# Softplus bound moved to ScalarE, the state's way to the residual moved from TensorE to block transposes, transfers and GpSimd

## What was changed

- Softplus: VectorE's bound on the exponential (`cap`) goes. ScalarE computes relu(17 - dl - dl_b) and then exp(17 - that), so one more pass for each of the four groups, and the logarithm follows on ScalarE itself.
- s: the eight TensorE transposes of a batch go. VectorE transposes s in 32x32 blocks (`transpose_s`), the SP queue issues 16 transfers (`move_s`), after those of x and before the load of x for step t+3, and GpSimd adds the result to the residual rows (`add_s`).
- VectorE's last addition of a batch stands at the start of the next step, before the statistics of x1.
- The low part of normalised x is taken by GpSimd, its high part by ScalarE in one pass for both halves.
- z's high and low parts share the buffers of s's, and the second phase has three slots for them where there were four. The first load of x is one transfer, and the second load is issued after the weight B.

The diff, cut to its core:

```diff
@@ -120,10 +121,11 @@
         s_lo = sb("s_lo", [P, CD, L], F32R)
+        s_blk = sb("s_blk", [P, 4 * TT * CD * 32])
+        s_tok = sb("s_tok", [P, 4, TT * CD * 32])
         gate = sb("gate", [P, CD, L])
         z_buf = sb("z_buf", [P, CD, L])
-        z_hi = sb("z_hi", [P, CD, L], F32R)
-        z_lo = sb("z_lo", [P, CD, L], F32R)
+        z_hi, z_lo = s_hi, s_lo
         x1 = sb("x1", [P, 2, TT, XW])
@@ -161,8 +163,8 @@
         NV = len(xc)
-        q_hi = [xs_hi[:, 0, :, :], xs_hi[:, 1, :, :], s_hi, z_hi]
-        q_lo = [xs_lo[:, 0, :, :], xs_lo[:, 1, :, :], s_lo, z_lo]
+        q_hi = [xs_hi[:, 0, :, :], xs_hi[:, 1, :, :], s_hi]
+        q_lo = [xs_lo[:, 0, :, :], xs_lo[:, 1, :, :], s_lo]
         NQ = len(q_hi)
@@ -298,13 +301,24 @@
-            for g in range(4):
-                sp.dma_start(x_in[32 * g:32 * g + 32, 0, :, :], x_plain[0, 32 * g:32 * g + 32]).then_inc(d_x[0], 16)
+            sp.dma_start(x_in[:, 0, :, :], x_plain[0]).then_inc(d_x[0], 16)
+            def move_s(n):
+
+                if absent(n):
+                    return
+                sp.wait_ge(v_sT, n + 1)
+                wait(sp, g_res, CD * n)
+                groups = s_blk[:, :].rearrange("p (g f) -> p g f", g=4)
+                for g in range(4):
+                    for j in range(4):
+                        sp.dma_start(s_tok[32 * g:32 * g + 32, j, :], groups[32 * j:32 * j + 32, g, :]).then_inc(d_sT, 16)
+
             w_dram = {"w1": w1T, "dl": dlT, "A": AT, "B": BT, "C": CT, "D": DT, "w2": w2T, "w3": w3T}
                     sp.dma_start(cols[:, :], columns).then_inc(d_cols, 16)
+                if name == "B":
                     load_x(1, 1)
@@ -341,6 +355,7 @@
                     move_x(t + 1, 1 - u)
+                move_s(t - 2)
                 if not absent(t + 3):
@@ -349,7 +364,7 @@
                     load_x1(0)
-                    sp.wait_ge(v_xnlo, CD * B)
+                    sp.wait_ge(g_xnlo, B - 1)
                     load_x1(1)
@@ -419,7 +434,10 @@
                 if m == 0:
-                    pe.wait_ge(v_xnlo, CD * n + CD)
+                    if first(n):
+                        pe.wait_ge(v_xnlo_0, 1)
+                    else:
+                        pe.wait_ge(g_xnlo, n)
                 if not absent(n - 2):
@@ -465,18 +483,11 @@
                     return
-                if half == 0:
-                    pe.wait_ge(a_s, CD * n + CD)
                 if absent(n + 2):
-                for e in range(2):
-                    for k in range(CD):
-                        pe.matmul(mb[:, half, e * D + k * P:e * D + (k + 1) * P],
-                                  s_buf[:, k, (2 * half + e) * P:(2 * half + e + 1) * P], ident[:, :],
-                                  is_transpose=True, start=(e == 0 and k == 0), stop=True, skip_group_check=True)
                 for k in range(CD):
@@ -485,8 +496,9 @@
                         for z, w in ((z_hi, w_hi), (z_hi, w_lo), (z_lo, w_hi)):
-                            done = pe.matmul(acc, z[:, k, tok], w["w3"][:, k, :], start=False, stop=True,
-                                             skip_group_check=True)
+                            done = pe.matmul(acc, z[:, k, tok], w["w3"][:, k, :], start=(k == 0 and e == 0 and w is w_hi
+                                                                                          and z is z_hi),
+                                             stop=True, skip_group_check=True)
                 done.then_inc(p_mix, 1)
@@ -586,19 +598,29 @@
+            def below_bound(n, j):
+
+                if absent(n):
+                    return
+                if first(n):
+                    act.wait_ge(v_wlo, 2)
+                    act.wait_ge(v_spb, 2)
+                act.wait_ge(p_dl, HD * n + j + 1)
+                act.activation(softp[:, j % 2, :], hb[:, 3 * (j % 2), :], ACT.Relu, scale=-1.0,
+                               bias=sp_b[:, j:j + 1]).then_inc(a_relu, 1)
+
             def exp_u(n, j):
                     return
-                if isinstance(n, int) and n == 0:
-                    act.wait_ge(v_wlo, 2)
-                act.wait_ge(p_dl, HD * n + j + 1)
-                act.activation(softp[:, j % 2, :], hb[:, 3 * (j % 2), :], ACT.Exp, bias=col("dl_b", j)).then_inc(a_exp, 1)
+                act.wait_ge(a_relu, HD * n + j + 1)
+                act.activation(softp[:, j % 2, :], softp[:, j % 2, :], ACT.Exp, scale=-1.0,
+                               bias=sp_b[:, HD:HD + 1]).then_inc(a_exp, 1)
                     return
-                act.wait_ge(v_cap, HD * n + j + 1)
+                act.wait_ge(a_exp, HD * n + j + 1)
                 act.activation(softp[:, j % 2, :], softp[:, j % 2, :], ACT.Ln, bias=1.0).then_inc(a_ln, 1)
@@ -619,21 +641,23 @@
                 act.wait_ge(g_xnorm, n + 1)
-                wait(act, v_xnlo, CD * n)
+                if isinstance(n, int) and n == 1:
+                    act.wait_ge(v_xnlo_0, 1)
+                wait(act, g_xnlo, n - 1)
                 for i in range(TT):
-            def xn_hi_of(n, r, c):
+            def xn_hi_of(n, r):
                 if absent(n):
                 if first(n):
-                    act.wait_ge(p_xT, CD * n + c + 1)
+                    act.wait_ge(p_xT, CD)
                 else:
                 wait(act, p_w1, CD * n)
-                act.activation(xn_hi[:, c, :], mb[:, c, :] if first(n) else xnT[:, c, :], ACT.Copy).then_inc(a_xnhi, 1)
+                act.activation(xn_hi[:, :, :], mb[:, :, :] if first(n) else xnT, ACT.Copy).then_inc(a_xnhi, 1)
@@ -667,6 +691,8 @@
                 wait(act, p_mix, 2 * n)
+                if not hi:
+                    wait(act, v_sT, n)
                 out_, done = (s_hi, a_shi) if hi else (s_buf, a_s)
@@ -680,6 +706,7 @@
                 act.wait_ge(v_z, CD * n + m + 1)
+                act.wait_ge(p_gate, CD * n + CD)
                 act.activation(z_hi[:, m, :], z_buf[:, m, :], ACT.Copy).then_inc(a_zhi, 1)
@@ -734,15 +761,16 @@
             def step(t, u):
+                below_bound(t - 1, 0)
+                hidden_hi(t - 2, u, 3)
                 exp_u(t - 1, 0)
-                xn_hi_of(t, u, 0)
+                xn_hi_of(t, u)
                 ln_1p(t - 1, 0)
-                exp_u(t - 1, 1)
-                hidden_hi(t - 2, u, 3)
-                xn_hi_of(t, u, 1)
+                below_bound(t - 1, 1)
                 if first(t):
                     split_hi_of("B")
+                exp_u(t - 1, 1)
                 ln_1p(t - 1, 1)
@@ -751,12 +779,14 @@
                 decay(t - 1, 0)
-                exp_u(t - 1, 2)
+                below_bound(t - 1, 2)
                 ssm_out(t - 2, 1, False)
                 ssm_out(t - 2, 1, True)
-                exp_u(t - 1, 3)
+                exp_u(t - 1, 2)
+                below_bound(t - 1, 3)
                 decay(t - 1, 1)
                 ln_1p(t - 1, 2)
+                exp_u(t - 1, 3)
                 ln_1p(t - 1, 3)
@@ -826,6 +856,10 @@
             x_aggregate(0)
+            dve.memset(sp_b[:, HD:HD + 1], SP_BOUND).then_inc(v_spb, 1)
+            dve.wait_ge(d_cols, 16)
+            dve.tensor_scalar(sp_b[:, 0:HD], cols[:, col_at["dl_b"]:col_at["dl_b"] + HD], -1.0, SP_BOUND,
+                              ALU.mult, ALU.add).then_inc(v_spb, 1)
@@ -862,14 +896,6 @@
-            def cap(n, j):
-
-                if absent(n):
-                    return
-                q = HD * n + j
-                dve.wait_ge(a_exp, q + 1)
-                dve.tensor_scalar(softp[:, j % 2, :], softp[:, j % 2, :], EXP_CAP, None, ALU.min).then_inc(v_cap, 1)
-
             def delta_of(n, j):
@@ -937,11 +963,9 @@
-            def xn_lo_of(n, c):
-                if absent(n):
-                    return
-                dve.wait_ge(a_xnhi, CD * n + c + 1)
-                dve.tensor_tensor(xn_lo[:, c, :], mb[:, c, :] if first(n) else xnT[:, c, :], raw_f32(xn_hi[:, c, :]), ALU.subtract).then_inc(v_xnlo, 1)
+            def xn_lo_first():
+                dve.wait_ge(a_xnhi, 1)
+                dve.tensor_tensor(xn_lo[:, :, :], mb[:, :, :], raw_f32(xn_hi[:, :, :]), ALU.subtract).then_inc(v_xnlo_0, 1)
@@ -950,6 +974,15 @@
                 dve.transpose(blocks, xn[:, :, :].rearrange("p i (j a) -> p j i a", j=2 * TT)).then_inc(v_xT, 1)
+
+            def transpose_s(n):
+
+                if absent(n):
+                    return
+                dve.wait_ge(a_s, CD * n + CD)
+                wait(dve, d_sT, 2 * P * n)
+                blocks = s_blk[:, :].rearrange("p (g i c a) -> p c i g a", g=4, i=TT, c=CD)
+                dve.transpose(blocks, s_buf[:, :, :].rearrange("p c (i g a) -> p c i g a", i=TT, g=4)).then_inc(v_sT, 1)
@@ -986,7 +1019,7 @@
                 if half == 0:
-                    dve.wait_ge(d_res, 16 * n + 16)
+                    dve.wait_ge(g_res, CD * n + CD)
                     wait(dve, d_store[r], nth(n - 2, r, 2))
@@ -1013,20 +1046,20 @@
             def step(t, u):
+                x_aggregate(t + 1)
```

(60 more changed lines are left out.)

## What the kernel has to compute

```python
u = silu(depthwise_conv3(layernorm(x) @ w1T) + conv_b)
delta = softplus(u @ dlT + dl_b)                    # 512 hidden channels
A_bar = exp(-delta * (u @ AT + A_b))
h = cumsum((u @ BT + B_b) * cumprod(A_bar))         # along the tokens
s = h @ CT + C_b + u @ DT + D_b                     # the state's output, "s" below
z = s * silu(s @ w2T)
x1 = x + s + z @ w3T
y = layernorm(x1) * ln_gamma + ln_beta
g = max(abs(y))                                     # over all sequences
out = x1 + clip(y * 128 / g, -127.99999, 127.99999) @ w_q * (g * beta / 128)
```

## Where the time went without the edit

| what | value |
|---|---|
| time, median of 3 runs | 1298.25 us (1298.09 to 1300.81) |
| the profiled execution's own time / its span | 1298.69 us / 1296.9 us |
| TensorE matmul busy | 1215.7 us, 94% |
| VectorE busy | 1254.2 us, 97% |
| ScalarE busy | 937.3 us, 72% |
| GpSimd busy | 540.6 us, 42% |
| DMA engines, mean busy share | 26.0% |

### Profiler output for the unedited kernel

The page is one execution under the profiler, slowest core; times in us unless marked ns, Lnnn a source line. Parts: engine busy times, 40 slices in busy tenths (PEclk is TensorE's granted clock), DMA queues, the critical chain, the costliest instruction groups (busy, mean ns, idle before and its releaser), DMA issues. The chain is left out here.

```text
span 1296.9 us, 20059 instructions
## 1 busy us (share of the span) xinstructions
PE 1215.7 (94%) x6029; PEld 1012.5 (78%) x6029; DVE 1254.2 (97%) x2031; ACT 937.3 (72%) x1560; POOL 540.6 (42%) x520
## 2 busy tenths in 40 slices
PE   3899999999999999999999999999999999967776
PEld 2688888888888888888888888888888888757775
DVE  6989999999999999999999999999999999979998
ACT  5667777777777777777777777777777776657884
POOL 1234434434443444334433434444444433326666
PEclk8899999999999999999999999999999999988999
DMA  6212122222212222212112212212222111134884
GB/s 174 70 33 66 50 62 62 62 61 62 65 49 65 65 65 65 65 50 63 53 60 62 61 62 61 64 53 61 65 65 65 49 46 53 39 125 160 281 261 162
DMA packets 103718, 102.47 MB, mean 79 GB/s; under 512 B 12288, under 2 KB 95232, under 8 KB 103680
## 3 DMA queue, kind: packets, MB, share of 16 engines
q1 hardware_dynamic: 103680, 102.02, 26.0%
HBM read 53.09 MB, written 32.63 MB: 66 GB/s over the span
## 5 line engine op out<-in xcount | busy, mean ns | idle before, releaser
L1201 POOL TENSOR_TENSOR h_lo<-temps,h_hi 128x512 fp32r<-128x512 f32 x128 | 216.5, 1701 | 229.1 <-ACT h_hi L616 229.1
L1209 POOL TENSOR_TENSOR z_lo<-z_buf,z_hi 128x512 fp32r<-128x512 f32 x64 | 82.0, 1300 | 226.9 <-ACT z_hi L683 226.9
L896 DVE TENSOR_TENSOR_SCAN temps<-temps 128x512 f32<-128x512 f32 x128 | 165.7, 1295 | 0.1
L916 DVE TENSOR_TENSOR_SCAN temps<-temps 128x512 f32<-128x512 f32 x128 | 154.8, 1209 | 0.0
L608 ACT ACTIVATE temps<-temps 128x512 f32<-128x512 f32 x128 | 80.6, 630 | 62.3 <-DVE temps L896 59.4
L602 ACT ACTIVATE temps<-temps 128x512 f32<-128x512 f32 x128 | 77.0, 627 | 63.9 <-DVE temps L871 63.7
L384 PE MATMUL hidden_banks<-xs_hi,dl_hi 128*128 128x512 f32 x256 | 102.2, 399 | 12.6 <-DVE xs_lo L972 11.0
L1187 POOL TENSOR_SCALAR x_tmp<-x_mv 128x4 f32<-128x4 f32 x32 | 27.4, 856 | 201.0 <-DVE x_mv L1012 201.0
L450 PE MATMUL misc_banks<-h_hi,C_hi 128*128 128x512 f32 x256 | 103.5, 404 | 5.5 <-POOL h_lo L1201 5.5
L616 ACT ACTIVATE h_hi<-temps 128x512 fp32r<-128x512 f32 x128 | 77.0, 624 | 36.3 <-DVE temps L916 36.3
L386 PE MATMUL hidden_banks<-xs_hi,dl_lo 128*128 128x512 f32 x256 | 102.2, 399 | 0.0
(11 more groups left out here) (205 smaller groups left out, 3820.8 us busy)
## 6 DMA issues: line engine op xcount, KB each, us to landing
x_in<-x SPq DMA_DIRECT2D x128, 128.0 KB, 2.6
x_res<-x SPq DMA_DIRECT2D x32, 512.0 KB, 3.5
xn<-x_in SPq DMA_DIRECT2D x496, 32.0 KB, 1.9
x_scratch<-x SPq DMA_DIRECT2D x30, 516.0 KB, 2.7
temps<-x_scratch SPq DMA_DIRECT2D x12, 516.0 KB, 4.9
out<-temps SPq DMA_DIRECT2D x12, 512.0 KB, 4.0
out<-x SPq DMA_DIRECT2D x6, 512.0 KB, 3.2
runs<-x_scratch SPq DMA_DIRECT2D x4, 516.0 KB, 4.5
```

Source lines behind the costliest of these rows:

```text
L896: dve.tensor_tensor_scan(out=cumul[:, j % 2, :], data0=delta[:, j % 2, :], data1=delta[:, j % 2, :], initial=0.0, op0=ALU.add, op1=ALU.byp ...
L916: dve.tensor_tensor_scan(out=hsum[:, j % 2, :], data0=gated[:, j % 2, :], data1=gated[:, j % 2, :], initial=0.0, op0=ALU.add, op1=ALU.bypa ...
L1201: pool.tensor_tensor(h_lo[:, r, j, :], hsum[:, j % 2, :], h_hi[:, r, j, :].bitcast(F32), ALU.subtract).then_inc(g_hlo, 1)
L1209: pool.tensor_tensor(z_lo[:, m, :], z_buf[:, m, :], z_hi[:, m, :].bitcast(F32), ALU.subtract).then_inc(g_zlo, 1)
```

## On the chip

Slower: a run takes 15.3% more time than it did.

| | before | after |
|---|---|---|
| time, median | 1298.8 us (1298.09 to 1300.81) | 1497.75 us (1496.27 to 1499.92) |
| ratio | | 1.1526, 95% interval 1.1513 to 1.1539 |
| span of the profiled execution | 1296.9 us | 1494.5 us |
| one repeated step | 34.66 us | 41.04 us, mean of four from 518.37 to 682.54 us |
| TensorE / VectorE busy | 94% / 97% | 84% / 80% |

The account below looks back on a forecast made before the run. It took a loop through the DMA queue as the bound: 28.3 us before the state transfers plus 10.2 for them, 38.5 us a step, 3.9 more than now, over 29 steps 113 us: 1411 us, range 1285 to 1428.

Parts of the forecast that it names:

- the direction: Whole kernel: slower than before, at a chance of 0.74, against 0.20 for faster and 0.06 for the same.
- By engine work alone the step would be 34.0 us, TensorE's.: One repeated step: TensorE loses transposes worth 0.7 us, VectorE about 2 us net, leaving 34.0 us.
- The change closes a loop through the DMA queue.: Repeated step: VectorE's early addition waits for GpSimd's sum, which waits for state transfers queued behind x's; 38.5 us a step.
- The price of a state transfer: SP queue: 0.64 us for each of 16 state transfers, adding 10.2; at 0.44 us the step is 35.3 us.
- The higher case: SP queue: state transfers at 0.64 us each, for a step of 38.5 us and a time of 1411 us.
- the term for VectorE's stretch from the addition to the end of the transpose of x: VectorE's list, x1's statistics to the end of x's transpose: 15.1 us before, about 13.6 us after the change.
- The ends should change by a few microseconds only.: Outside the repeated steps: only a few microseconds of change, with the growth of 113 us put on 29 steps.
- The other terms: Loop: 10.2 us to issue x's transfers, 1.9 to the last landing, 2.6 for GpSimd's additions, 10.2 for state transfers.

## Afterwards

### Why the direction was right and the size was not

The main cause of the 199 us is the state's new way to the residual. It closes a loop once a step: VectorE's addition, VectorE's list up to the transpose of x, 16 transfers of x, 16 of the state, GpSimd's sum, the next addition. In the changed kernel one turn takes 40.92 us by the trace, where a step took 34.66 us before. With that way alone undone the kernel took 1343.5 us in place of 1497.75, so it makes 154 us. With 8 of the 16 state transfers it took 1368.8 us. With all of them, but issued ahead of those of x, it took 1402.1 us (one run each). Of the other 45 us, 39 went when one instruction of VectorE's list that the change had put later went back to its place as well (last point below). The direction and the loop were forecast; the size, 1411 us, was not.

Point by point:

- "By engine work alone the step would be 34.0 us, TensorE's." No run measured that floor with the state's path in place. The removal of work did happen: VectorE's busy time fell from 1254.2 to 1201.9 us, and the step grew all the same.
- "The change closes a loop through the DMA queue." Right, link by link. The Trainium skill, Perfetto Trace Analysis, section What "DMA-bound" means, counts the sequencer that issues the transfers among the things that can bind, and takes a track of solid DMA slices as the sign. The trace agrees in part: the queue issues for 20.4 us without a break, from 656.77 to 677.19 us, but it issues for only 23 us of a step of 41. What bound was the issue time inside a loop, with the engines for the transfers 23% busy.
- The price of a state transfer. The forecast left open whether it costs 0.64 us, as the other transfers within SBUF, or 0.44 us or less. It is 0.63 us (10.07 us for 16). The higher case was the right one, and by it the forecast said 38.5 us a step.
- The step that failed: the term for VectorE's stretch from the addition to the end of the transpose of x was 13.6 us; it measured 16.4 us. It had been summed as if all inputs were there. Of the 2.8 us, 2.25 are one wait. The loop made TensorE wait 4.4 us; after that the granted clock was 0.50, the products that yield s ran 0.43 us apart and not 0.24, and VectorE then waited 2.25 us for s inside the stretch. With TensorE kept busy by 20 throwaway products a step the clock stayed at 1.00, that wait was 0.32 us, the stretch 14.5 us and the kernel took 1456.7 us. So 41 of the 87 us of the miss come from the low clock. The rest of the stretch, 14.5 us where 13.6 were put, is 0.9 us a step or some 25 us over 28 steps, by my estimate. The Trainium skill, TensorE: Matmul & The Clock Gate, section What's actually happening, has the clock at 1.2 or 2.4 GHz by how busy the engine has lately been; the two levels are what this trace shows.
- A second step failed: "The ends should change by a few microseconds only." The forecast multiplied by 29 steps, and the trace has 28 that grew, by 6.4 us each (34.6 to 41.0), 179 us. The ends grew by 18 us besides: 10.3 us ahead of the first store of x1 and 8.0 us behind the last. With the state's path undone the part behind the last store is no longer than before; what in it costs the 8 us was not isolated.
- The other terms were nearly right. The issue of all 32 transfers took 20.4 us as forecast, and the next addition came 0.2 us after the sum. The sum on GpSimd started 1.3 us after the last issue where 1.9 us were put: the 1.9 us run from the issue of a transfer to its landing, and the 0.6 us of its own issue were already in the 20.4.
- What the forecast did not look for: a second limit below the loop. The change also moved the second low part of s behind the two passes for the running extremes and the transpose of x, 3.4 us of VectorE's list. In a kernel whose TensorE is full, TensorE then waits 1.4 us a step ahead of the gate product. With the state's path undone and nothing else, 45 us of loss remained; with this one instruction back at its place as well the kernel took 1304.7 us, 39 us less. No run moved that instruction with the state's path in place, so what it costs there is not shown. The bound on ScalarE, which looked the likelier culprit, makes about 3 us, hardly more than the noise: with the state's path undone and the bound back on VectorE the kernel took 1340.5 us against 1343.5.

Open: the last 6 us (1304.7 against 1299.2 us in the same comparison) are not isolated. The step is not longer there (34.60 us). By the profiled executions, 1301.0 against 1296.9 us, the difference lies ahead of the first store of x1 (116.3 us in place of 112.1), where the change reorders the first loads and steps; no run took that apart. The state's path was undone as a whole: what the addition's place at the start of the next step costs by itself was not run, nor whether the path could pay with its transfers taken out of the loop.

### What to carry to other kernels

Before work leaves a full engine, follow the new way of its result once around until it comes back to the engine's list, and add queue issue, landing and the work in the list between entry and exit: if that is more than one step, the saving is void. Here it was 40.9 us against a step of 34.7, and putting the addition one step later did not make room. Add to that sum what the wait itself causes: here it let TensorE's clock fall, and that made the loop longer. In a list that feeds a full engine, the order is part of the cost: moving one 0.65 us instruction behind 3.4 us of others cost 39 us.

### What the runs showed of the hardware

- The 16 state transfers of 32 KB, with 1 KB runs, took 0.63 us each to issue, the same as those of x with 512 B runs (0.64 us), while a 512 KB load of the residual rows took 0.38 us. The number and kind of transfers count here, not bytes or the length of the runs.
- More work on TensorE made the kernel faster: 20 products a step whose result is thrown away, 1497.75 to 1456.7 us, with the granted clock at 1.00 and not 0.94 in the window from 500 to 800 us.
- GpSimd's sum and VectorE's scan took longer where they overlapped. In the changed kernel GpSimd's sum meets an idle VectorE and takes 1.27 us (median of 64); with the state's transfers issued first it meets a scan, and it takes 2.22 us (median of 64). The timelines of VectorE and GpSimd in that kernel:

```profile
632.06 2.25 DVE L942 TENSOR_TENSOR_SCAN temps<-temps 128x512 f32<-128x512 f32 x1
...
631.02 4.39 POOL L1262 TENSOR_TENSOR x_res<-x_res,s_tok 128x512 f32<-128x512 f32 x2
```

The scan takes 2.25 us here, where its median in the changed kernel is 1.21, and the pair of sums 4.39 us in place of 2.49. The Trainium skill, SBUF — State Buffer, section Who interferes with whom, says that a VectorE instruction with two inputs in SBUF contends with a GpSimd instruction that reads SBUF; the trace agrees, and no run here measures the two instructions by themselves.
